# An attention kernel's GpSimd polynomial, done in one piece ahead of the token tile's split instead of in two halves around it

### Which function is being tuned?

```python
cos = jnp.einsum('bhsd,bhtd->bhst', q, k)          # q, k of unit length
g_dist = jnp.arccos(jnp.clip(cos, -1.0 + EPS, 1.0 - EPS))
attn_score = (1.0 + g_dist) ** (-3.2)
n_r = jnp.sum(attn_score, axis=-1)
n_c = jnp.sum(attn_score, axis=-2)
k_tilde = (n_r ** -1)[..., :, None] * attn_score * (n_c ** -1)[..., None, :]
probs = k_tilde / jnp.maximum(jnp.sum(k_tilde, axis=-1, keepdims=True), 1e-12)
out = jnp.einsum('bhst,bhtd->bhsd', probs, v)
```

### Which lines change?

The first half, the split and the second half become the whole polynomial and then the split. No operation is added, removed or resized. The program changes in the steps that have a split, 16 of 64; in the others the order of GpSimd's operations is what it was.

```diff
                 def emit(k, m, beside):
-                    raised = has(k, m + 1) and powered(k, m + 1)
-                    if raised:
+                    if has(k, m + 1) and powered(k, m + 1):
                         power_start(k, m + 1)
-                        for j in range(PAIRS - 1, PAIRS // 2 - 1, -1):
+                        for j in range(PAIRS - 1, -1, -1):
                             power_pair(k, m + 1, j)
+                        power_end(k, m + 1)
                     if beside == "weights" and old_token(k, m):
                         token_parts(expert(k, m))
-                    if raised:
-                        for j in range(PAIRS // 2 - 1, -1, -1):
-                            power_pair(k, m + 1, j)
-                        power_end(k, m + 1)
                     if has(k, m + 2):
                         for i in range(BT):
                             square(k, m + 2, i)
```

### What does the profiler show before the change?

One profiled execution on the slowest core, in us unless ns is written; L12 is line 12 of the kernel. 1 busy time (PEld: TensorE's weight loads), 2 busy tenths in 40 slices (PEclk: granted clock), 3 DMA queues, 4 the chain that ended last, 5 costly groups with the idle time before them and its releaser, 6 DMA issues.

```text
span 5171.2 us, 40891 instructions
## 1 busy us (share of the span) xinstructions
PE 3043.0 (59%) x10488; PEld 817.8 (16%) x10622; DVE 4127.9 (80%) x4298; ACT 4712.2 (91%) x1261; POOL 3294.5 (64%) x1980
## 2 busy tenths in 40 slices
PE   5554555655555555555555656566556565565799
PEld 3001111111111100000011111111111111111344
DVE  5778888878888877878779787888878887878577
ACT  4999988988989999999999999999999999999621
POOL 3466667677677766776667666676666766667000
PEclk8667776676667666666667778686877868686899
DMA  3000000000000100000010101010000101010200
GB/s 93 7 4 22 20 27 29 19 21 26 23 27 23 33 6 11 10 10 10 8 32 27 37 10 46 10 49 14 31 31 26 37 15 46 5 53 2 83 32 13
DMA packets 98910, 132.67 MB, mean 26 GB/s; under 512 B 37095, under 2 KB 74614, under 8 KB 98743
## 3 DMA queue, kind: packets, MB, share of 16 engines
q1 hardware_dynamic: 97167, 127.55, 7.9%
q0 software_dynamic: 576, 2.10, 0.1%
q10 hardware_dynamic: 1000, 1.31, 0.1%
HBM read 98.82 MB, written 31.98 MB: 25 GB/s over the span
## 4 chain that ended last, share of the span: by engine, by line
ACT 50%; issue 21%; POOL 10%; DVE 9%; PE 7%; DMA 0%; DVEq 0%; POOLq 0%; ACTq 0%; SPq 0%
ACT X L1618 12%; ACT X L1602 11%; ACT X L1610 9%; ACT X L1591 9%; POOL X L1503 7%; ACT X L1638 5%; DVE X L1233 5%; PE psum L1858 3%; ACT X L1634 2%; PE psum L1038 2%; ACT L1602 2%; POOL series L1528 1%; POOL series L1524 1%; DVE X L1219 1%; DVE ncol L1245 1%
## 5 line engine op out<-in xcount | busy, mean ns | idle before, releaser
L1038 PE MATMUL psum<-stacks 128*128 128x512 bf16 x3962 | 1608.8, 498 | 983.7 <-DVE X L1233 475.7
L1503 POOL TENSOR_TENSOR X<-X 128x2048 f32<-128x2048 f32 x504 | 1797.9, 3603 | 105.6 <-DVE X L1219 105.6
L1233 DVE TENSOR_TENSOR X<-psum,X 128x1024 f32<-128x1024 f32 x1024 | 1186.6, 1218 | 455.1 <-ACT X L1602 437.6
L1219 DVE TENSOR_SCALAR X<-psum 128x1024 f32<-128x1024 f32 x1024 | 1198.4, 1218 | 126.8 <-PE psum L1038 95.6
L1064 PE MATMUL psum<-X,vp 128*32 128x512 f32 x4096 | 666.4, 813 | 988.0 <-DVE vp L1258 988.0
L1245 DVE TENSOR_REDUCE ncol<-X 128x4 f32<-128x8192 f32 x111 | 963.4, 8679 | 176.8 <-ACT X L1638 151.2
L1591 ACT ACTIVATE X<-X,consts 128x10240 f32<-128x10240 f32 x126 | 891.7, 7112 | 120.2 <-POOL X L1503 120.2
L1602 ACT ACTIVATE X<-X 128x4096 f32<-128x4096 f32 x256 | 904.9, 3605 | 0.7
L1610 ACT ACTIVATE X<-X 128x4096 f32<-128x4096 f32 (+2 forms) x192 | 871.5, 4602 | 5.5 <-DVE X L1233 5.5
L1618 ACT ACTIVATE X<-X,consts 128x15872 f32<-128x15872 f32 (+1 forms) x64 | 866.4, 13538 | 0.8
L1638 ACT ACTIVATE X<-X 128x7680 f32<-128x7680 f32 (+1 forms) x111 | 748.7, 6786 | 2.0
(11 more groups left out here) (213 smaller groups left out, 2027.8 us busy)
## 6 DMA issues: line engine op xcount, KB each, us to landing
V<-expert_w SPq DMA_DIRECT2D x64, 512.0 KB, 3.5
stacks<-qk_parts SPq DMA_DIRECT2D x256, 64.0 KB
stacks<-qk_parts SPq DMA_DIRECT2D x62, 192.0 KB
head_out<-evac SPq DMA_DIRECT2D x32, 256.0 KB, 2.0
qk_parts<-V SPq DMA_DIRECT2D x192, 32.0 KB, 1.5
qk_parts<-X SPq DMA_DIRECT2D x42, 128.0 KB, 2.0
expert_w<-u_t SPq DMA_DIRECT2D x17, 256.0 KB, 2.6
rows<-in_L_ffn_Wr_dram SPq DMA_DIRECT2D x16, 256.0 KB, 2.8
```

Source lines behind the costliest of these rows:

```text
L1038: return nc.tensor.matmul(dst, stacks[:, 1, buf, keys:keys + P], stacks[:, 0, buf, q0:q0 + n], start=True, stop=True)
L1219: nc.vector.tensor_scalar(X[:, m % 2, i, j * CW:(j + 1) * CW], ps_cos[j % 2], -CLIP, CLIP, ALU.max, ALU.min).then_inc(cos_ok, 1)
L1233: nc.vector.tensor_tensor(part, ps_cos[j % 2], part, ALU.mult).then_inc(cos_ok, 1)
L1503: nc.gpsimd.tensor_tensor(own, own, own, ALU.mult).then_inc(square_ok, 1)
```

### How fast was the old version?

| | before |
|---|---|
| median time of 3 runs | 5173.87 us (5171.82 to 5177.43) |
| profiled execution: time / span | 5173.03 / 5171.2 us |
| ACT busy | 4712.2 us (91%) |
| DVE busy | 4127.9 us (80%) |
| POOL busy | 3294.5 us (64%) |
| PE busy | 3043.0 us (59%) |
| idle of ACT before L1591, until POOL's L1503 | 120.2 us |
| mean granted TensorE clock | 0.742 |

### Faster or slower?

Run time went down by 1.5%.

| | before | after |
|---|---|---|
| median time | 5173.74 us (4 runs) | 5095.92 us (5091.11 to 5099.31, 4 runs) |
| ratio, with 95% interval | | 0.9849 (0.9837 to 0.9862) |
| profiled execution: time / span | 5173.03 / 5171.2 us | 5091.11 / 5089.3 us |
| ACT busy | 4712.2 us (91%) | 4711.4 us (93%) |
| DVE busy | 4127.9 us (80%) | 4114.0 us (81%) |

The kernel is 77.8 us faster. The last row of the table is the distance between the starts of the first and the last L1542 (542.9 to 1729.0 us before, 546.0 to 1657.2 after): a step with a split is 5.0 us shorter, 80 us in 16 steps, of 81.9 us between the two profiled spans. So nearly the whole gain lies in the steps whose program changed.

The account below looks back on a forecast made before the run. The prediction took ScalarE, starved by GpSimd's squares, to set the pace, then VectorE and TensorE. Gaining 4.9, losing 2.5 and regaining 1.7 left some 4.1 us in 16 steps, 66 us: 5107 us, range 5070 to 5136.

Parts of the forecast that it names:

- The second half fits GpSimd's idle time: GpSimd before the token split: the polynomial's second half, about 10 to 11 us, fits 10.80 us idle; squares start earlier.
- All of ScalarE's wait for the squares can go: ScalarE's first logarithm in steps with a split: its whole wait, about 118 us over 16 steps, can go, not all gained.
- VectorE and TensorE become the limit: At the second tile's multiplication, cosines queue behind TensorE's adds; start about 832.1 instead of 837.0, gaining about 4.9 us a step.
- VectorE's small operations are held up by GpSimd: VectorE's chain of small operations, now beside GpSimd's work: three or four held up, costing about 2.5 us a step.
- The scaling of values gets back 1.7 us a step: VectorE's scaling of values, held up by GpSimd's squares before the change, should get back about 1.7 us a step.
- The sum: Over the 16 steps with a split: some 4.1 us gained in each, 66 us in all.
- The first term: VectorE's multiplications in a step with a split: an earlier second tile gains about 4.9 us a step.
- The mis-sized term: VectorE's chain of small operations: delays by GpSimd, forecast to cost about 2.5 us a step.
- The way to a slower kernel: Most of VectorE's 16-operation chain held up 0.63 us each: 10 us a step, about 5260 us; chance of slower 0.04.

### Why the time fell, and why by no more

**The main cause.** In 16 of the 64 steps ScalarE's logarithm had to wait for GpSimd's squares, and the squares stood behind half a polynomial that GpSimd had put off until after the token split, although it had been idle 10.8 us before that split, waiting for VectorE. Doing that half in the idle time let the squares start 4.0 us after the split's start instead of 15.0. ScalarE's wait for them, 120.2 us, went to zero, and a step with a split fell from 79.07 to 74.08 us. With the new order kept and only the squares made to wait (for VectorE's fifth clip, so that they started 11.6 to 13.4 us after the split's start) the kernel took 5184.3 us against 5173.5 before the change, and the wait came back at 121.5 us. That it was 10.8 us slower than before goes with VectorE's small operations, which took 3.7 us a step more there. So the start of the squares is the cause, and the mere order of the two pieces of work is not.

**Point by point.**

- *The second half fits GpSimd's idle time and the split stays in place: right.* The forecast set 10 to 11 us of work against 10.80 us of idle time. Afterwards GpSimd still idled 3.7 us before the split in the step read. The fit is looser than forecast because the polynomial starts on VectorE's first multiplied tile, and between that tile and the split VectorE now also waits for TensorE (1.8 us in the step read) and has the longer chain (1.9 us in that step, 1.4 in the mean).
- *All of ScalarE's wait for the squares can go, and not all of it is gained: right.* 120.2 us of wait went, and 39 us came back as a wait of ScalarE's arctan for VectorE's multiplications (5.5 to 44.5 us). 120.2 − 39 is 81 us, against 82 us by the two profiled spans.
- *VectorE and TensorE become the limit, since TensorE does its adds before the second tile's cosines: right.* VectorE now does the first tile and then waits, 51.6 us in 16 waits. With the last four tiles' adds put behind the cosines in 8 of the 16 steps the kernel took 5079.3 us against 5095.9, and VectorE's waits fell to 21.8 us in all.
- *VectorE's small operations are held up by GpSimd for 2.5 us a step: the mechanism right, the size too large.* The chain grew by 1.4 us a step. With the second half cut to 16 of 512 columns, so that GpSimd was done ahead of the chain, the chain was back at its old lengths and the kernel took 5076.8 us against the 5095.9 of the change alone. The forecast 2.5 us were four delays of 0.63 us, a mean from a later stage. Here GpSimd's polynomial ends in the middle of the chain, and only what is issued before that is delayed.
- *The scaling of values gets back 1.7 us a step: right,* 1.6 by its mean times (1041 to 225 ns, twice a step). Its share of the time was not tried by itself.
- *The sum.* The forecast was 4.9 us a step for the earlier multiplications, less 2.5 for the hold-ups, plus 1.7 for the scaling: 4.1 us in 16 steps, 66 us. Measured: 5.0 us a step. The first term came out as forecast: behind the 16 splits the multiplications ended, in the mean, 26.65 us after the last scaling of values before the change and 21.77 us after it, 4.9 us sooner. (Their second tile started 4.4 us sooner; the rest is that they ran 0.4 us quicker.) The mis-sized term, the hold-ups, accounts for the difference: 4.9 − 1.4 + 1.6 is 5.1 us a step, or 82 us, against 77.8 measured.
- *The way to a slower kernel, about 5260 us with most of the chain held up at 10 us a step, did not come about.* Its price left out the 1.7 us that the scaling of values gets back: with it the loss is 10 − 4.9 − 1.7, 3.4 us a step, and the time about 5230 us. It needed GpSimd to be at work through the whole chain. The timeline of one step of the changed kernel shows it ending at 764.07 us (763.03 + 1.04), when 10 of the 15 operations of the chain (L1387 to L1394) were still to come:

```profile
761.58 1.27 POOL L1528 TENSOR_TENSOR series<-series,pair 128x512 f32<-128x512 f32 x1 [0.18 <-POOL series L1524]
761.69 1.20 DVE L1389 TENSOR_SCALAR small<-small 128x33 int32<-128x33 int32 x1
762.92 0.19 DVE L1391 TENSOR_TENSOR small<-small 128x33 f32<-128x33 f32 x1
763.03 1.04 POOL L1534 TENSOR_TENSOR X<-series 128x512 f32<-128x512 f32 x1 [0.18 <-POOL series L1528]
763.15 0.97 DVE L1392 TENSOR_TENSOR small<-small 128x33 f32<-128x33 f32 x1
...
764.15 0.18 DVE L1393 TENSOR_SCALAR small<-small 128x33 f32<-128x33 f32 x1
```

A held-up operation does not show as idle time. It shows as a longer operation that ends when GpSimd's does: L1389 ends at 762.89 and GpSimd's L1528 at 762.85, L1392 at 764.12 and L1534 at 764.07. The next one, with GpSimd idle, takes 0.18 us. The Trainium skill, in "SBUF — State Buffer", section "🔬 SBUF: two separate sides", says that VectorE and GpSimd share one pair of ports under an exclusive lock, which the engine that comes first keeps for its whole instruction, and that a VectorE operation with two SBUF inputs (against a GpSimd operation that reads SBUF), or in a mode that takes both ports, needs it. The trace agrees: these delays end within 0.05 us of the GpSimd operation's end.

TensorE's clock does not explain the gain. From 560 to 1640 us the granted clock was 0.70 of full speed before and 0.77 after, but 0.75 with the squares made to wait, which was no faster than before the change, and 0.75 with the adds moved, which was faster than the change at 0.77. The 32 adds behind the last scaling took 5.4 us in the mean before the change and 5.2 after it, so little of the 5.0 us a step can be theirs.

The clock does move the new limit from step to step. In the changed kernel these adds took 3.64 us in 4 of the 16 steps (at 813.98 us, for one) at a granted clock of 1.00, the 2.4 GHz level, and 5.1 to 6.6 us in the others, as in the step behind that one, at a mean of 0.68:

```profile
885.99 5.34 PE L1064 MATMUL psum<-X,vp 128*32 128x512 f32 x32 [3.87 <-DVE vp L1258]
```

So VectorE's wait of 1.8 us for TensorE in the step read, the one with the adds at 813.98 us, is a short one; the mean is 3.2 us. In the step read before the change the adds took 5.12 us, so 1.5 us of what the two steps differ by, up to the second tile, comes from faster adds and not from the new order.

### What carries over to other kernels?

When an engine idles on a wait and work that needs nothing from that wait stands behind it in its queue, compare the length of that work with the idle time; if it fits, moving it ahead is worth at most what the next engine waits for, here 7.5 us a step, of which 5.0 were gained. The gain ends at the next limit, so before counting on all of the wait look for the engine that will be ready next and at what stands first in the queue that feeds it: here VectorE's 8.3 us of idle time gave way to a TensorE queue that had adds in front of the cosines. Work moved into idle time on GpSimd can also meet VectorE's short operations: a chain of 15 dependent ones lost 1.4 us a step here, and it lay on the path, for with half of GpSimd's polynomial cut down the kernel was 19 us faster.

### What did the runs show of the hardware?

Not every VectorE operation was held up by GpSimd. In the changed kernel's step shown above a sum that reads 512 columns of SBUF (L1384) ran from 760.37 to 761.06 us, all inside a GpSimd operation that ran from 760.14 to 761.41, and took its usual length (0.69 us, the same as before the change, when GpSimd was idle):

```profile
760.14 1.27 POOL L1524 TENSOR_TENSOR series<-series,square_t 128x512 f32<-128x512 f32 x1 [0.18 <-POOL series L1528]
760.37 0.69 DVE L1384 TENSOR_REDUCE small<-V 128x32 f32<-128x512 f32 x1
761.09 0.35 DVE L1387 TENSOR_SCALAR small<-small 128x33 f32<-128x33 f32 x1
```

The element-wise operation of 33 columns behind it, with one input tensor, waited for GpSimd's end (761.44 against 761.41 us) and took 0.35 us instead of 0.18. Nor did the multiplications of 1024 columns with one operand in PSUM change, 1219 ns before and 1220 after, though GpSimd worked beside more of them.
